# Graph layer on one core: counting a group's one-hots on VectorE, and a different share-out of the degree histogram

## The diff under test

In the second stage VectorE adds up the 8 one-hot tiles of a group right after making them (a `tensor_reduce` over the tiles into `hot_sum`, 128x48), and TensorE makes one product with ones in place of eight, behind a wait of its own. In the first stage `LATER_TURNS` has 16 letters in place of 17: 9 V, 5 G and 2 S where there were 10 V, 4 G and 3 S. Over all 98 groups that makes 58 V, 24 G and 16 S; before, there were 61, 18 and 19. The ring of `lo_hotp` has 3 buffers in place of 2.

```diff
+G_RING = 3
-LATER_TURNS = 'VSVGVVGVSVVGVSVGV'
+LATER_TURNS = 'VGVSVGVVGVSGVVGV'
...
-            lo_hotp = sb1("lo_hotp", [P, 2, HT, P], BF16)
+            lo_hotp = sb1("lo_hotp", [P, G_RING, HT, P], BF16)
...
-                        if i >= 2:
-                            pool.wait_ge(s_hist, pooled[i - 2] + 1)
+                        if i >= G_RING:
+                            pool.wait_ge(s_hist, pooled[i - G_RING] + 1)
...
+            hot_sum = sb2("hot_sum", [P, 2, W], BF16)
...
-                        for t in range(TILES):
-                            last = nc.tensor.matmul(grp_ps[0:1, at + CW:at + CW + W], ones_b[:, :], hot[:, g % 2, t, :],
-                                                    start=(t == 0), stop=(t == TILES - 1))
-                        last.then_inc(s_grp, 1)
+                        pe.wait_ge(s_hotsum, g + 1)
+                        nc.tensor.matmul(grp_ps[0:1, at + CW:at + CW + W], ones_b[:, :], hot_sum[:, g % 2, :],
+                                         start=True, stop=True).then_inc(s_grp, 1)
...
                             ALU.is_equal).then_inc(s_hot, 1)
+                        dve.wait_ge(s_hot, g + 1)
+
+                        with nc.allow_low_precision("whole numbers up to 8"):
+                            nc.vector.tensor_reduce(hot_sum[:, g % 2, :], hot[:, g % 2, :, :].rearrange("p t w -> p w t"),
+                                                    AX_X, ALU.add).then_inc(s_hotsum, 1)
```

More of the change, by code:

```diff
@@ L293, in _ @@
                         pool.wait_ge(s_pairs1, 2 * (sum(g * HT >= t1 for _, t1 in PAIR_PARTS) + 1))
-                        if i >= 2:
-                            pool.wait_ge(s_hist, pooled[i - 2] + 1)
+                        if i >= G_RING:
+                            pool.wait_ge(s_hist, pooled[i - G_RING] + 1)
                         nc.gpsimd.tensor_tensor(
-                            lo_hotp[:, i % 2, :, :].rearrange("p t (c two) -> p t c two", two=2),
+                            lo_hotp[:, i % G_RING, :, :].rearrange("p t (c two) -> p t c two", two=2),
                             iota_half[:, :].rearrange("p (c two) -> p c two", two=2).unsqueeze(1)
@@ L470, in steps @@
                             act.wait_ge(s_lowp, k + 1)
-                            low = lo_hotp[:, k % 2, :, :].rearrange("p t n -> p (t n)")
+                            low = lo_hotp[:, k % G_RING, :, :].rearrange("p t n -> p (t n)")
                             last = nc.scalar.activation(low, low, ACT.Sign)
@@ L537, in histogram @@
                             pe.wait_ge(s_step, stepped.index(g) + 1)
-                            into, low = step_ps, (lo_hotp[:, pooled.index(g) % 2, :, :] if g in pooled
+                            into, low = step_ps, (lo_hotp[:, pooled.index(g) % G_RING, :, :] if g in pooled
                                                   else lo_step[:, signed.index(g) % 2, :, :])
@@ L626, in build @@
             s_rows = [sem(f"s_rows{q}") for q in range(RING)]
-            s_hot = sem("s_hot")
+            s_hot = sem("s_hot"); s_hotsum = sem("s_hotsum")
             s_grp = sem("s_grp")
```

## The computation

```
out_deg = max(segment_sum(1, src), 1)
t1  = x @ W1
msg = (t1[src] + (x[src] * x[dst]) @ W2) / (sqrt(out_deg[src]) * sqrt(out_deg[dst]))
agg = segment_sum(msg, dst)
e   = where(in_cnt > 0, t1 + agg, 0) + b
e   = leaky_relu(e, 0.01);  e = e / max(norm(e), 1e-12)
out = layernorm(x + e)
```

## The kernel as it stood

| | us |
|---|---|
| median of 3 runs | 1073.99 (1073.94 to 1074.44) |
| the profiled execution | 1074.59 |
| its span (what the trace covers) | 1072.8 |
| TensorE busy | 910.1 (85%) |
| VectorE busy | 695.2 (65%) |
| GpSimd busy | 673.0 (63%) |
| ScalarE busy | 483.8 (45%) |

### Profiler output for the unedited kernel

The page is one execution under the profiler, slowest core; times in us unless marked ns, Lnnn a source line. Parts: engine busy times, 40 slices in busy tenths (PEclk is TensorE's granted clock), DMA queues, the critical chain, the costliest instruction groups (busy, mean ns, idle before and its releaser), DMA issues.

```text
span 1072.8 us, 31264 instructions
## 1 busy us (share of the span) xinstructions
PE 910.1 (85%) x13011; PEld 809.1 (75%) x13011; DVE 695.2 (65%) x1512; ACT 483.8 (45%) x1263; POOL 673.0 (63%) x672
## 2 busy tenths in 40 slices
PE   3365550399999999999999999999999999999993
PEld 2255550278888888898898898898898888888882
DVE  8998989835456556556656664665665656655642
ACT  5799987423334334333433333333433433433421
POOL 4536650377777777777777777777677677777000
PEclk9996655589999999999999999999999999999996
DMA  9200004755556656655666666665555555656000
GB/s 316 66 1 2 2 2 154 260 159 159 166 167 178 179 166 179 178 168 168 180 177 169 179 177 171 177 178 170 156 167 170 165 171 166 176 157 168 23 23 18
DMA packets 68118, 155.82 MB, mean 145 GB/s; under 512 B 12006, under 2 KB 37668, under 8 KB 67972
## 3 DMA queue, kind: packets, MB, share of 16 engines
q0 software_dynamic: 40144, 123.12, 40.4%
q1 hardware_dynamic: 27828, 30.65, 8.8%
HBM read 137.69 MB, written 16.03 MB: 143 GB/s over the span
## 4 chain that ended last, share of the span: by engine, by line
PE 69%; ACT 10%; DVE 9%; POOL 6%; issue 4%; DMA 1%; DVEq 1%; POOLq 0%
PE g_ps L871 39%; PE grp_ps L833 8%; PE emb_ps L910 8%; PE win_ps L852 8%; ACT yp L478 6%; POOL y_rows L732 6%; ACT lo_hotp L472 3%; PE grp_ps L839 2%; PE uvT_ps L898 2%; DVE xs L445 2%; DVE yp L431 1%; DVE yp L327 1%; DMA y_rows<-y_parts,idx_tab 1%; DVE lo_hot L364 1%; PE grp_ps L887 1%
## 5 line engine op out<-in xcount | busy, mean ns | idle before, releaser
L732 POOL DMA_INDIRECT y_rows<-y_parts,idx_tab x616 | 587.1, 953 | 200.4 <-issue 184.6
L871 PE MATMUL g_ps<-yp,counts 128*128 128x256 bf16 (+1 forms) x4410 | 567.3, 273 | 0.0
L871 PEld LDWEIGHTS g_ps<-yp,counts 128*128 128x128 f16 x4410 | 406.8, 98 | 47.9
L765 ACT CAST counts<-win_ps 128x392 f16<-128x392 f32 x480 | 231.6, 484 | 461.1 <-PE win_ps L852 458.0
L982 DVE TENSOR_TENSOR key_hot<-iota_w,pairs 128x1568 f16<-128x1568 f16 x120 | 116.9, 974 | 262.0 <-PE win_ps L852 260.7
L852 PE MATMUL win_ps<-key_hot,lo_hot 128*128 128x98 f16 x1920 | 167.6, 210 | 47.7 <-DVE lo_hot L982 46.7
L852 PEld LDWEIGHTS win_ps<-key_hot,lo_hot 128*128 128x128 f16 x1920 | 129.9, 99 | 69.2 <-DVE lo_hot L982 47.7
L982 DVE TENSOR_TENSOR lo_hot<-iota_w,pairs 128x2048 f16<-128x2048 f16 x120 | 146.9, 1224 | 49.4 <-PE win_ps L852 48.6
L833 PEld LDWEIGHTS grp_ps<-hot,y_rows 128*128 128x128 bf16 x3696 | 104.1, 96 | 15.5 <-DMA y_rows<-y_parts,idx_tab 7.5
L833 PE MATMUL grp_ps<-hot,y_rows 128*128 128x48 bf16 x3696 | 106.4, 183 | 9.9 <-DMA y_rows<-y_parts,idx_tab 5.3
L296 POOL TENSOR_TENSOR lo_hotp<-iota_half,lo 128x2048 bf16<-128x2048 bf16 x18 | 64.7, 3608 | 51.4 <-PE step_ps L543 51.3
(11 more groups left out here) (133 smaller groups left out, 718.6 us busy)
## 6 DMA issues: line engine op xcount, KB each, us to landing
y_rows<-y_parts,idx_tab POOLq DMA_INDIRECT x616
y_parts<-yp SPq DMA_DIRECT2D x6, 1344.0 KB, 5.1
xs<-in_x_dram SPq DMA_DIRECT2D x1, 6144.0 KB
xb<-in_x_dram SPq DMA_DIRECT2D x48, 128.0 KB
out_dram<-o_sb SPq DMA_DIRECT2D x48, 128.0 KB
src_i<-in_src_t_dram SPq DMA_DIRECT2D x1, 784.0 KB, 4.7
y_parts<-yp SPq DMA_DIRECT2D x1, 768.0 KB, 4.4
y_parts<-yp SPq DMA_DIRECT2D x1, 576.0 KB, 5.5
```

The lines of the kernel that those rows point to most:

```text
L732: nc.gpsimd.indirect_dma_start(out=y_rows[:, g % RING, t, :], out_offset=None, in_=y_dram[:, :], in_offset=bass.IndirectOffsetOnAxis(ap=id ...
L765: nc.scalar.copy(counts[:, c % 2, :, i * WN:(i + 1) * WN], win_ps[:, i % 2, 0:KEYS].rearrange("p (d s) -> p s d", s=BLOCKS)).then_inc(s_cn ...
L871: last = nc.tensor.matmul(g_ps[:, c % 2, 0:n], counts[:, c % 2, s, :], yp_1[:, s, m * D:m * D + n], start=(s == 0 and m == PARTS - 1), sto ...
```

## A guess before measuring

ScalarE was taken to bound the histogram and TensorE the second stage, with GpSimd's gathers a second bound there. Savings of 12.0 + 3.2 = 15.2 us gave a median of 1058.8 us, range 1052.5 to 1065.5.

## Timing with the edit

The kernel now needs 0.68% less time.

The changed kernel takes 1066.93 us (median, 1066.57 to 1067.32) against 1074.22 us for the kernel before on the same chip: ratio 0.9932, 95% interval 0.9919 to 0.9944. It is faster by 7.3 us where 15.2 had been forecast. The sign was right, the size was not: the time lies above the range of 1052.5 to 1065.5.

A forecast was written before the change was run, and what follows sets the result against it.

The forecast's parts named there:

- TensorE's term: Second stage: seven counting products fewer save 0.177 us a group, over 68 groups 12.0 us (8.2 to 17.3).
- The rival of shrinking borders: Second stage: gaps around the counting products shrink too, saving 0.254 us a group, 17.3 us; 1053.5 us in all; chance 0.13.
- Price: nothing: Second stage: VectorE's added sum, 0.65 us more a group, fits its free time and costs the kernel nothing.
- The upper bound by L403: Second stage: VectorE's sum takes at most 0.67 us, from the per-element rate of an operation reading with a stride.
- the forecast's 0.65 us: Second stage: VectorE's extra time per group, 0.55 us for the sum plus about 0.1 waiting on its own one-hots.
- VectorE's sum holds TensorE up: Second stage: where waits for accumulate and windows already stand, the sum takes back half of the 12.0; 1064.8 us; chance 0.11.
- The histogram's 3.2 us: First stage: ScalarE's shorter queue brings the histogram's last product to 154.6 us, a gain of 3.2 us.
- the histogram gives nothing: First stage: three engines at 98 to 100% with small rings wait on each other, no gain; 1062.0 us; chance 0.13.
- Small claims: Second stage: the profile after would show GpSimd no longer waiting for a group.

The follow-up runs named there:

- Experiment six: Kernel before plus an unused VectorE sum behind the one-hots, reading its 384 elements in the order they lie; eight counting products kept: 1074.30 us, ratio 1.0003.
- eight: Changed kernel with each group's sum moved in VectorE's order from behind its one-hots to behind accumulate of the group before: 1062.47 us, ratio 0.9892.
- experiment five: Kernel before plus the sum on VectorE behind the one-hots, unused, TensorE keeping its eight counting products: 1079.01 us, ratio 1.0048.
- both repairs: Changed kernel with GpSimd's third histogram op waiting for the list keys and each sum moved behind the previous group's accumulate: 1059.70 us, ratio 0.9867.

## Review

### Why the prediction was wrong

**TensorE's term was right.** One counting product keeps both borders and seven are gone: 0.17 us a group measured, 0.177 forecast. The rival of shrinking borders fell; the wait on `s_hotsum` cost nothing visible.

**"Price: nothing" for VectorE was the first step that failed**, and two things lie in it. The sum was sized from L327, which reads one tile's row in order; the change reads with a step, and that costs 1.10 us and not 0.55. The upper bound by L403 (0.67) was no bound. And I looked for what stands behind the sum in four places (one-hots, `lo_hot`, the accumulate that TensorE already waited for, the first windows), but not at an accumulate that was just in time. That of group 29 was one, with 0.56 us to spare; even the forecast's 0.65 us would have been 0.09 too much there. Experiment six shows that 0.55 us fits but for 0.02 to 0.09 us a time, so the mis-sized duration decides; eight shows that the order could have made room for 1.1 us too. The price is 714.3 - 707.7 = 6.6 us gained in place of 11.9, or 5.3 us lost, and experiment five measures 5.1 by itself. Of the 5.3, 8 x 0.58 = 4.6 us are the late accumulates, and most of the rest is in the longer waits at the groups 13, 21 and 45. Those at 13 and 45 are there with both repairs too, and the kernel before has one like them at 61; their cause stays open. The rival "VectorE's sum holds TensorE up" named the right engine and wait and came near in size (6.0 us taken back), but at the groups where TensorE waited already; the loss is at others.

**The histogram's 3.2 us was the second step that failed.** ScalarE's queue was counted rightly, but from an anchor, TensorE's list at 62.12 us, that I took as fixed. With three buffers VectorE's list keys come 3.4 us later, that list at 65.29 in place of 62.12 (3.2 us), and the end 3.1 us after the forecast. What I had checked of GpSimd was whether it keeps up; that it disturbs was left out, though L397 in the kernel before (4.02 us, against 2.29 for L398 with the same form) was a sign of the collision. The rival "the histogram gives nothing" has the right size for this term, by luck, and the wrong reason: the margins between the three engines held, and ScalarE never waited for GpSimd's op. The Trainium skill, "SBUF — State Buffer", section "Who interferes with whom", says that VectorE and GpSimd share one pair of SBUF ports, that an op of `tensor_scalar` in a two-port mode takes it for its whole duration as a GpSimd op does, and that the later one waits. By that rule the third early op was to be priced: as an estimate, one GpSimd op of 3.61 us put in front of VectorE's second, against 3.4 measured. The trace agrees on the order: each VectorE op ends 2.1 to 2.2 us after GpSimd's lets go, and the third GpSimd op ends 3.4 us after VectorE's first. That these `tensor_scalar` ops run in a two-port mode no run here shows; 2.29 us for 1920 elements is no faster than the `tensor_tensor` behind them (2.18).

Put together: 15.2 forecast, less 5.3 and 3.1 (the histogram's end is 157.66 where 154.6 was forecast), is 6.8 us; 7.3 were measured. With both causes taken away the kernel is at 1059.7 us, where 1058.8 was forecast.

**Small claims.** GpSimd was to wait no longer for a group in the second stage. It still waits, 8.4 us in place of 13.6: its gathers at 10.0 us a group run ahead of TensorE's 10.56 until the ring is full, and that costs nothing.

### What to carry to other kernels

An engine with a third of its time free can still be late: before work is put in its queue, look at each operation behind it that another engine takes up at once, also where no wait shows yet. A further buffer is not free of side effects: it moves a producer's work to an earlier time, so ask what else runs there. And a duration from the trace carries over only to an operation that reads its memory in the same way.

### What the hardware showed unexpectedly

- A sum of 8 elements for each of 48 results takes 0.553 us when the eight are neighbours, and 1.10 us when they are 96 bytes apart; with 4 elements it is 0.48 us at a step of 96 or of 192 bytes, with 6 (96 bytes) it is 0.79.
- A two-byte subtraction on GpSimd (3.61 us alone) and a `tensor_scalar` of VectorE on 1920 int32 (2.29 us alone) do not overlap at all: 5.55 and 5.71 us when they meet. VectorE's `tensor_tensor` for the one-hots is not touched by the same GpSimd op: in the kernel before it takes 1.22 us beside it (GpSimd's first two ops run from 36.17 to 43.34) as it does with GpSimd idle (54.88).

```profile
36.61 1.22 DVE L364 TENSOR_TENSOR lo_hot<-iota_w,lo 128x2048 bf16<-128x2048 bf16 x1
```

- A block of products with a single column of weights has a border of about 0.11 us on each side, from start to start: 518.77 to 518.88 behind the eighth of eight before, and 516.50 to 516.62 behind the only one now. Its own products start 0.025 us apart, so a border is as much as four more of them.
